# Attention between two feed-forwards on eight cores: the four engine queues written in another order

**Profile.** How to read it: one execution, slowest core, us unless ns; L and a number is a source line. 1 busy time by engine, 2 the same in 40 slices (tenths; PEclk the granted TensorE clock), 3 DMA queues, 4 the chain that set the end, 5 groups by cost and what they waited for, 6 DMA issues and landing times.

```text
span 77.0 us, 1860 instructions; the slowest of 8 cores (75.6 to 77.0 us)
## 1 busy us (share of the span) xinstructions
PE 70.2 (91%) x610; PEld 58.9 (76%) x610; DVE 56.2 (73%) x230; ACT 47.1 (61%) x141; POOL 26.6 (35%) x52
## 2 busy tenths in 40 slices
PE   4986698999989899999999999999999999987970
PEld 4975574867767786795999887798999999867950
DVE  0070876955999949746979999999999393278880
ACT  6104202189596636689889999699599854532200
POOL 5055000379996496654703091120000000055000
DMA  0858999999999610000000000000000000000004
GB/s 6 231 87 231 283 272 323 301 339 353 380 325 285 281 43 0 9 4 0 0 0 4 0 0 9 0 0 4 0 0 9 0 0 0 0 0 9 0 0 136
DMA packets 2793, 7.56 MB, mean 98 GB/s; under 512 B 544, under 2 KB 1376, under 8 KB 2400
## 3 DMA queue, kind: packets, MB, share of 16 engines
q1 hardware_dynamic: 2560, 7.31, 30.8%
q10 hardware_dynamic: 224, 0.13, 0.6%
HBM read 7.18 MB, written 0.26 MB: 97 GB/s over the span
## 4 chain that ended last, share of the span: by engine, by line
PE 81%; DMA 8%; SPq 2%; DVE 2%; ACT 2%; issue 2%; DVEq 0%
PE bank L830 16%; PE bank L976 13%; PE bank L1006 12%; DMA fw<-in_ffn_w 8%; PE bank L1037 8%; PE bank L1052 5%; PE bank L861 5%; PE bank L957 5%; PE bank L942 4%; PE bank L914 3%; PE bank L1055 2%; PE bank L891 2%; SPq L301 2%; PE bank L849 1%; PE bank L837 1%
## 5 line engine op out<-in xcount | busy, mean ns | idle before, releaser
L469 ACT ACTIVATE qb_nope<-qb_nope,low 128x128 f32<-128x128 f32 (+1 forms) x32 | 14.3, 453 | 0.3 <-DVE low L737 0.3
L737 DVE CUSTOM_DVE_ANT_0 qb_nope<-bank,consts 128x128 f32<-128x128 f32 (+1 forms) x32 | 9.8, 350 | 0.5 <-issue 0.5
L372 POOL TENSOR_TENSOR qnat<-qr 128x256 f32<-128x256 f32 x8 | 6.2, 777 | 7.9 <-DVE qr L726 7.9
L478 ACT COPY probT<-bank 128x512 f32<-128x512 f32 x12 | 7.0, 586 | 2.9 <-PE bank L830 2.9
L752 DVE TENSOR_TENSOR qb_nope<-qb_nope,inv 128x512 f32<-128x512 f32 x12 | 8.6, 717 | 0.2
L368 POOL TENSOR_TENSOR qr<-qnat,consts 128x256 f32<-128x256 f32 x8 | 6.6, 821 | 5.9 <-ACT qnat L452 5.9
L452 ACT ACTIVATE qnat<-bank,rms 128x512 f32<-128x512 f32 x8 | 5.5, 685 | 3.3 <-PE bank L976 3.3
L830 PE MATMUL bank<-consts,qb_nope 128*128 128x128 f32 x48 | 7.4, 277 | 0.0
L976 PE MATMUL bank<-wq_hi,qlT 128*128 128x512 f32 x16 | 7.0, 436 | 0.3 <-DVE qlT L681 0.3
L339 POOL TENSOR_SCALAR b_var<-b_mv 128x1 f32<-128x1 f32 x2 | 0.4, 220 | 17.7 <-DVE b_mv L567 17.7
L1037 PE MATMUL bank<-probT,kc 128*64 128x128 f32 x96 | 6.5, 278 | 0.0
(11 more groups left out here) (161 smaller groups left out, 185.4 us busy)
## 6 DMA issues: line engine op xcount, KB each, us to landing
wo_t<-in_wo_t SPq DMA_DIRECT2D x2, 1024.0 KB, 19.8
rotary_raw<-in_rotary SPq DMA_DIRECT2D x1, 1024.0 KB, 12.0
qb_nope<-in_qb_nope SPq DMA_DIRECT2D x2, 384.0 KB, 10.2
qb_nope<-in_qb_nope SPq DMA_DIRECT2D x1, 768.0 KB, 13.7
wk_raw<-in_wk SPq DMA_DIRECT2D x1, 512.0 KB, 9.1
wv_raw<-in_wv SPq DMA_DIRECT2D x1, 512.0 KB, 15.5
qkv_wt<-in_qkv_w SPq DMA_DIRECT2D x1, 320.0 KB, 6.4
x_sb<-in_x SPq DMA_DIRECT2D x1, 256.0 KB, 3.0
```

The lines of the kernel that those rows point to most:

```text
L372: nc.gpsimd.tensor_tensor(qnat[:, n % QBUF, :, KL:KD], qr1[:, n % 2], qr2[:, n % 2], ALU.add).then_inc(rot_ready, 1)
L469: last = nc.scalar.activation(prob[:, n % BUF, part], neg[:, n % BUF, part], ACT.Exp, scale=-1.0, bias=low[:, t, h:h + 1], accum_out=den[: ...
L478: nc.scalar.copy(probT[:, n % BUF, :], probT_ps[:]).then_inc(probT_ready, 1)
L737: last = nc.vector.tensor_tensor_reduce(neg[:, n % BUF, part], score_ps[n % 2][:, part], mask[:, S - width:S], 1.0, BIG, ALU.add, ALU.min, ...
```

**Starting point.**

- median of 3 runs (lowest to highest): 79.36 us (79.08 to 80.5)
- time of the profiled execution: 79.07 us
- its span, slowest core (all cores): 77.0 us (75.6 to 77.0)
- TensorE matmul busy: 70.2 us, 91%
- TensorE weight load busy: 58.9 us, 76%
- VectorE busy: 56.2 us, 73%
- ScalarE busy: 47.1 us, 61%
- GpSimd busy: 26.6 us, 35%
- share of TensorE in the chain that ended last: 81%

**Task.**

```python
x = x + 0.5 * ffn(layernorm(x))     # top-8 gated low-rank branch beside a base product
x = x + attn(layernorm(x))
x = x + 0.5 * ffn(layernorm(x))

def attn(h):                         # 16 heads, 256 tokens, 256 channels
    q = rmsnorm(h @ w_qa.T, g_qa) @ w_qb.T          # 192 latents -> 16 x (128 + 64)
    ckv, k_pe = split(h @ w_kva.T, [64])            # 64 latents and 64 rotary channels
    k_nope, v = split(rmsnorm(ckv, g_kva) @ w_kvb.T) # per head 128 + 128
    q_pe, k_pe = rope(q_pe), rope(k_pe)
    attn = softmax(causal([q_nope, q_pe] @ [k_nope, k_pe].T * 192 ** -0.5))
    return (attn @ v) @ w_o.T

def ffn(x):
    top_v, top_i = top_k(repeat(sigmoid(x @ router_W.T), 2) + biases, 8)
    gating = scatter(top_v, top_i) / sum(top_v) * 8
    return x @ base_W.T + 2 * ((x @ A.T) * gating) @ B.T
```

**Change tried.** Only the dictionary `ORDER` is written anew, from the middle of the first feed-forward to the last one. Every word is still there once, and every wait, load and instruction of a stage is as it was.

```diff
--- before.py
+++ after.py
@@ -63,48 +63,48 @@
 ORDER = {
     "tensor": """
         fill.0.6 fill.0.8 fill.0.13 fill.0.15 fill.0.24 fill.0.2 fill.0.18 fill.0.19 fill.0.11 turn_x_f.0.0
-        fill.0.25 turn_x_f.1.0 route_f.0.0 route_f.1.0 base_f.0.0 base_f.1.0 center.0.0 turn_h_f.0.0
-        turn_h_f.1.0 lora_f.0.0 lora_f.1.0 absorb.0.0 turn_x_q.0.0 absorb.1.0 turn_x_q.1.0 qkv.0.0 qkv.1.0
-        latents.0.0 center.0.1 latents.1.0 absorb.0.1 absorb.1.1 chunk.0.0 absorb.0.2 absorb.1.2 keys.0.0
-        chunk.1.0 absorb.0.3 absorb.1.3 turn_q.0.0 chunk.0.1 scores.0.0 turn_q.1.0 chunk.0.2 keys.1.0 wvo.0.0
-        turn_q.0.1 chunk.0.3 scores.0.1 turn_q.0.2 chunk.1.1 wvo.0.1 scores.0.2 turn_q.0.3 chunk.1.2 scores.0.3
-        turn_q.1.1 turn_p.0.0 scores.1.0 scores.1.1 chunk.1.3 turn_p.0.1 scores.1.2 scores.1.3 turn_q.1.2
-        turn_p.0.2 values.0.0 wvo.0.2 values.0.1 wvo.0.3 turn_p.0.3 scores.1.4 scores.1.5 turn_q.1.3 turn_p.1.0
-        values.0.2 values.0.3 turn_p.1.1 project.0.0 turn_p.1.2 scores.1.6 scores.1.7 turn_p.1.3 values.1.0
+        fill.0.25 turn_x_f.1.0 route_f.0.0 route_f.1.0 base_f.0.0 center.0.0 turn_h_f.0.0 base_f.1.0
+        turn_h_f.1.0 lora_f.0.0 lora_f.1.0 turn_x_q.0.0 absorb.0.0 absorb.1.0 turn_x_q.1.0 qkv.0.0 qkv.1.0
+        latents.0.0 latents.1.0 center.0.1 chunk.0.0 absorb.0.1 absorb.1.1 absorb.0.2 keys.0.0 chunk.1.0
+        absorb.1.2 absorb.0.3 absorb.1.3 turn_q.0.0 chunk.0.1 scores.0.0 turn_q.1.0 chunk.0.2 wvo.0.0 turn_q.0.1
+        keys.1.0 chunk.0.3 scores.0.1 turn_q.0.2 chunk.1.1 wvo.0.1 scores.0.2 turn_q.0.3 chunk.1.2 scores.0.3
+        turn_q.1.1 turn_p.0.0 scores.1.0 chunk.1.3 scores.1.1 turn_p.0.1 turn_q.1.2 scores.1.2 scores.1.3
+        turn_p.0.2 wvo.0.2 wvo.0.3 values.0.0 values.0.1 turn_p.0.3 scores.1.4 scores.1.5 turn_p.1.0 values.0.2
+        values.0.3 turn_p.1.1 turn_q.1.3 project.0.0 turn_p.1.2 scores.1.6 scores.1.7 turn_p.1.3 values.1.0
         values.1.1 values.1.2 turn_p.1.4 project.0.1 turn_p.1.5 values.1.3 values.1.4 values.1.5 turn_p.1.6
         project.1.0 turn_p.1.7 project.1.1 values.1.6 values.1.7 turn_x_b.0.0 project.1.2 project.1.3
-        route_b.0.0 turn_x_b.1.0 route_b.1.0 base_b.1.0 mid.0.0 turn_h_b.0.0 base_b.0.0 keep.0.0 turn_h_b.1.0
+        route_b.0.0 turn_x_b.1.0 route_b.1.0 base_b.1.0 mid.0.0 keep.0.0 turn_h_b.0.0 base_b.0.0 turn_h_b.1.0
         lora_b.0.0 keep.0.3 lora_b.1.0 keep.0.1
     """,
     "scalar": """
         turn_x_f.0.0 turn_x_f.1.0 gate_f.0.0 gate_f.1.0 turn_h_f.0.0 turn_h_f.1.0 turn_x_q.0.0 turn_x_q.1.0
-        absorb.0.0 rotary_w.0.0 rotary_w.0.1 rotary_w.0.2 latents.0.0 squares.0.0 latents.1.0 squares.1.0
-        chunk.0.0 absorb.0.1 absorb.0.2 keys.0.0 rotary_w.0.3 chunk.1.0 absorb.0.3 turn_q.0.0 chunk.0.1
-        turn_q.1.0 chunk.0.2 keys.1.0 wvo.0.0 turn_q.0.1 chunk.0.3 exps.0.0 turn_q.0.2 chunk.1.1 exps.0.1
-        turn_q.0.3 exps.0.2 chunk.1.2 turn_q.1.1 turn_p.0.0 exps.0.3 wvo.0.1 chunk.1.3 turn_p.0.1 exps.1.0
-        turn_q.1.2 turn_p.0.2 exps.1.1 wvo.0.2 wvo.0.3 o.0.0 turn_p.0.3 exps.1.2 turn_q.1.3 turn_p.1.0 exps.1.3
-        turn_p.1.1 o.0.1 turn_p.1.2 exps.1.4 exps.1.5 turn_p.1.3 exps.1.6 turn_p.1.4 exps.1.7 turn_p.1.5 o.1.0
-        turn_p.1.6 o.1.1 turn_p.1.7 o.1.2 o.1.3 turn_x_b.0.0 gate_b.0.0 turn_x_b.1.0 gate_b.1.0 turn_h_b.0.0
-        mid.0.0
+        absorb.0.0 rotary_w.0.0 latents.0.0 squares.0.0 rotary_w.0.1 rotary_w.0.2 squares.1.0 latents.1.0
+        chunk.0.0 rotary_w.0.3 keys.0.0 absorb.0.1 chunk.1.0 absorb.0.2 absorb.0.3 turn_q.0.0 chunk.0.1
+        turn_q.1.0 chunk.0.2 turn_q.0.1 keys.1.0 chunk.0.3 exps.0.0 turn_q.0.2 wvo.0.0 chunk.1.1 exps.0.1
+        turn_q.0.3 chunk.1.2 exps.0.2 turn_q.1.1 turn_p.0.0 wvo.0.1 exps.0.3 turn_q.1.2 turn_p.0.1 exps.1.0
+        turn_p.0.2 exps.1.1 chunk.1.3 wvo.0.2 o.0.0 wvo.0.3 turn_p.0.3 exps.1.2 turn_p.1.0 exps.1.3 turn_p.1.1
+        turn_q.1.3 exps.1.4 o.0.1 turn_p.1.2 exps.1.5 turn_p.1.3 exps.1.6 turn_p.1.4 turn_p.1.5 o.1.0 exps.1.7
+        turn_p.1.6 o.1.1 turn_p.1.7 o.1.2 o.1.3 turn_x_b.0.0 gate_b.0.0 turn_x_b.1.0 gate_b.1.0 mid.0.0
+        turn_h_b.0.0
     """,
     "vector": """
         norm_f.0.0 norm_f.0.1 norm_f.1.0 norm_f.1.1 shift_f.0.0 shift_f.1.0 gate_f.0.0 gate_f.0.1 gate_f.0.2
         gate_f.1.0 gate_f.0.3 gate_f.1.1 gate_f.0.4 gate_f.0.5 gate_f.1.2 gate_f.0.6 gate_f.1.3 gate_f.1.4
-        gate_f.1.5 gate_f.1.6 center.0.0 add_f.0.0 norm_q.0.0 add_f.1.0 norm_q.0.1 pair.0.0 gains.0.0 norm_q.1.0
-        norm_q.1.1 absorb.0.0 raw.0.0 raw.1.0 latents.0.0 center.0.1 key_rotary.0.0 keys.0.0 latents.1.0
-        rotate.0.0 absorb.0.1 absorb.0.2 key_rotary.1.0 keys.1.0 rotate.1.0 absorb.0.3 rotate.0.1 keys_low.0.0
-        turn_q.1.0 scores.0.0 rotate.0.2 keys_low.1.0 rotate.0.3 scores.0.1 rotate.1.1 invert.0.0 wvo.0.0
-        scores.0.2 scale_p.0.0 invert.0.1 scores.0.3 scale_p.0.1 invert.0.2 scores.1.0 turn_q.1.1 scores.1.1
-        rotate.1.2 scale_p.0.2 invert.0.3 scale_p.0.3 scores.1.2 wvo.0.1 invert.1.0 scale_p.1.0 scores.1.3
-        turn_q.1.2 rotate.1.3 wvo.0.2 o.0.0 invert.1.1 scale_p.1.1 scores.1.4 wvo.0.3 turn_q.1.3 invert.1.2
-        scale_p.1.2 scores.1.5 invert.1.3 scale_p.1.3 o.0.1 scores.1.6 invert.1.4 scores.1.7 scale_p.1.4
-        invert.1.5 scale_p.1.5 invert.1.6 add_p.0.0 scale_p.1.6 invert.1.7 scale_p.1.7 o.1.0 norm_b.0.0 o.1.1
-        o.1.2 norm_b.0.1 o.1.3 add_p.1.0 norm_b.1.0 gate_b.0.0 norm_b.1.1 gate_b.0.1 gate_b.0.2 gate_b.0.3
+        gate_f.1.5 gate_f.1.6 gains.0.0 add_f.0.0 add_f.1.0 center.0.0 norm_q.0.0 norm_q.0.1 norm_q.1.0
+        norm_q.1.1 raw.0.0 absorb.0.0 pair.0.0 raw.1.0 latents.0.0 key_rotary.0.0 keys.0.0 center.0.1
+        latents.1.0 key_rotary.1.0 rotate.0.0 keys.1.0 absorb.0.1 keys_low.0.0 absorb.0.2 rotate.1.0 absorb.0.3
+        rotate.0.1 turn_q.1.0 rotate.0.2 scores.0.0 keys_low.1.0 scores.0.1 rotate.0.3 invert.0.0 scale_p.0.0
+        scores.0.2 rotate.1.1 wvo.0.0 scores.0.3 invert.0.1 rotate.1.2 scale_p.0.1 scores.1.0 turn_q.1.1 wvo.0.1
+        scores.1.1 invert.0.2 invert.0.3 scale_p.0.2 scores.1.2 invert.1.0 scale_p.0.3 scale_p.1.0 scores.1.3
+        turn_q.1.2 wvo.0.2 rotate.1.3 invert.1.1 o.0.0 scale_p.1.1 wvo.0.3 scores.1.4 invert.1.2 scale_p.1.2
+        turn_q.1.3 scores.1.5 invert.1.3 scale_p.1.3 o.0.1 invert.1.4 scale_p.1.4 scores.1.6 scores.1.7
+        invert.1.5 scale_p.1.5 invert.1.6 add_p.0.0 scale_p.1.6 o.1.0 invert.1.7 scale_p.1.7 norm_b.0.0 o.1.1
+        norm_b.0.1 o.1.2 o.1.3 add_p.1.0 norm_b.1.0 gate_b.0.0 norm_b.1.1 gate_b.0.1 gate_b.0.2 gate_b.0.3
         gate_b.0.4 gate_b.0.5 gate_b.0.6 gate_b.1.0 gate_b.1.1 gate_b.1.2 gate_b.1.3 gate_b.1.4 gate_b.1.5
         base_add.0.0 gate_mid.0.0 gate_b.1.6 add_b.0.0 add_b.1.0
     """,
     "gpsimd": """
-        norm_f.0.0 norm_f.1.0 norm_q.0.0 norm_q.1.0 rotary_w.0.0 rotary_w.0.1 rms.0.0 rotary_w.0.2 rms.1.0
+        norm_f.0.0 norm_f.1.0 norm_q.0.0 norm_q.1.0 rotary_w.0.0 rms.0.0 rotary_w.0.1 rotary_w.0.2 rms.1.0
         rotate.0.0 rotate.1.0 rotary_w.0.3 rotate.0.1 rotate.0.2 rotate.0.3 rotate.1.1 rotate.1.2 rotate.1.3
         norm_b.0.0 norm_b.1.0
     """,
```

**Outcome.** The kernel now needs 1.8% more time.

| | before | after |
|---|---|---|
| median of 4 runs (lowest to highest) | 79.22 us (78.9 to 80.5) | 80.43 us (80.05 to 80.93) |
| ratio after / before, 95% interval | | 1.0175 (1.012 to 1.023) |
| time of the profiled execution | 79.07 us | 80.93 us |
| its span, slowest core (all cores) | 77.0 us (75.6 to 77.0) | 79.0 us (75.8 to 79.0) |
| mean of the eight cores' spans | 76.25 us | 77.25 us |

The new order is slower by 1.75%. Of the 2.0 us between the two spans 0.7 us is busy time of TensorE and the rest is idle time.

A forecast was written before the change was run, and what follows sets the result against it. TensorE was taken to bound the kernel. Idle time of 0.35 + 0.36 + 0.31 = 1.02 us, less about 0.2 us, gave a gain of about 0.8 us, from 79.36 to 78.5 us (range 77.6 to 79.6).

The forecast's parts named there:

- I take off about 0.2 us for a new wait where the first chunk no longer has absorption work ahead of it.: At the first chunk, without absorption work ahead of it, a new TensorE wait was to cost about 0.2 us.
- The product of the low-rank branch (0.35 us): At 12.33 us, TensorE's 0.35 us wait for ScalarE's copy was to be hidden by the second base product.
- The query product of tile 1 (0.36 us): At 22.91 us, TensorE's 0.30 us wait for VectorE's latents was to go, with 0.06 us beside it.
- The query transposes (0.31 us): At 25.75 us, 0.31 us of idle time was to go, the first chunk being evicted about a microsecond earlier.
- The way to the other side: From 45 to 60 us, VectorE waiting for ScalarE could stop TensorE twice, 0.6 us each, giving about 79.8 us.

**Why the prediction was wrong.**

It said 78.5 us, faster by 0.8 us; measured were 80.43 us against 79.22, slower by 1.75%.

**The main cause was not in the sum.** On VectorE's queue the change moves the sum of the two weight halves from ahead of tile 1's statistics to between the two copies of the raw latents. There it meets GpSimd's subtraction of 1.26 us, takes 1.47 to 1.56 us on seven cores of eight instead of 0.49 us, and TensorE, which had no idle time from 14 to 20 us, waits 1.67 to 1.75 us for the second copy. That lengthens the path from the qkv product to TensorE's position 212 (a place among its recorded instructions, waits included, counted from 0) by 1.61 us in the mean, against 1.00 us for the whole span. With the sum alone put back the wait was 0.36 us on all cores; with the sum moved late in the old order (and the tile's copy and the absorption subtraction exchanged), TensorE waited 0.82 to 1.34 us, the way from the qkv product to the query transposes grew from 10.20 to 11.51 us, and the time was 1.016 of the old one (0.997 to 1.035). The kernel after took 11.55 us for that way. So by the traces the late sum is enough to bring the loss. Putting it back alone did not undo the loss: the way fell only to 11.19 us, since a second wait, ahead of the query transposes, grew. The 0.36 us that stay are, by the rows and not by a run of their own, a smaller cost of TensorE's new queue, which no longer has a product between the transposes of the two tiles' raw latents. With the sum and one absorption group put back the ratio was 1.0002 (0.9923 to 1.0081), and the absorption group alone left the path from the qkv product to the query transposes as it was (11.59 against 11.55 us).

**"I take off about 0.2 us for a new wait where the first chunk no longer has absorption work ahead of it."** This is the term that failed. At the first chunk no wait came. The new wait stood two stages earlier in TensorE's queue, at the transposes of tile 1's raw latents, and was 1.67 to 1.75 us on seven cores of eight. The absorption work that was taken from ahead of the chunk could not have filled it, as it stands behind these transposes in both orders. The step followed TensorE's queue and did not ask which VectorE stages the new queue puts ahead of each result that TensorE takes.

**The product of the low-rank branch (0.35 us).** The wait is gone: the second base product stands between the transpose and that product, and where each of the eight cores had waited 0.17 to 0.51 us for this transpose or the product behind it, none does now. But nothing came of it. From the first base product to the qkv product TensorE took 6.70 us in the mean, before it 6.69 us; what took up the time is not shown.

**The query product of tile 1 (0.36 us).** The wait of 0.30 us is gone. It had been there on two cores of eight only, a mean of 0.08 us (in a second trace of the same kernel on four cores of seven, 0.16 us): a term read on the slowest core was booked for all.

**The query transposes (0.31 us).** The idle time should have vanished, since the first chunk is evicted earlier. It rose from 0.11 to 0.72 us in the mean. Its releaser in the profile was "issue", that is nothing that the profile shows, and to book it as a wait for the chunk's eviction had no ground in the rows. On the slowest core of the kernel after, the queries that are transposed were written by 25.67 us and the first weight load ran at 26.39 us, but its matmul only at 27.91 us. So it waits for no result. It is best explained by TensorE's instructions themselves. Wherever it appears it stands at the same position, 443, and the first transposition's matmul starts 0.8 to 1.7 us after a 16 KB packet of the instruction queue has landed, in the midst of the weight loads (after, slowest core: landed at 26.49 us, restart at 27.91). With 32 more instructions at the start of the queue the gap was gone and the packet early. The Trainium skill, "Runtime: NRT & Kernel Launch", section "Instruction fetch mechanics", says that each engine's instructions are refilled in blocks of 16 KiB by a DMA queue of its own, and that the cost of a block is mostly hidden. That the packets are of 16,384 bytes the trace confirms; that the cost is hidden it confirms for the later four packets, behind which no such gap stands, and not for the first, with up to 1.45 us here.

How the two waits go together is fitted to the traces, not tested. Of the positions tried, the packet's start follows position 212 most evenly in all eight traces, that with the padding included: 4.8 to 5.6 us behind it in the medians of the cores, where at position 196 they spread from 5.7 to 8.7. If the block is asked for there, the packet's delay, its landing and the restart set a least time from 212 to 443 while the weights load: 7.1 to 9.0 us on the cores that show the gap. Then a delay ahead of 212, such as the main wait, pushes back all that follows, and work saved behind it is not won. One thing does not fit well. With the sum alone put back position 212 came 1.16 us sooner behind the qkv product, but the packet followed 5.6 us behind it instead of 4.9, and the query transposes came only 0.36 us sooner. Why that stretch was 0.5 us longer than in the kernel before with the sum alone put back, and 0.3 us longer with the absorption group put back as well, stays open.

**The way to the other side** was looked for from 45 to 60 us, where VectorE is nearly full. Nothing happened there: TensorE was busy 15.00 of 15.00 us, and from the query transposes on the new order took 51.06 us against 51.54. That is no clear gain of the new order, as the old order with the late sum took 51.25 us and the new one without the second wait 51.58 us. With both waits gone, in the kernel with 32 more instructions, the way from the qkv product to the end was 61.58 us against 61.75 and 61.91 us in two traces of the kernel before: of the 0.8 us that was forecast, 0.2 to 0.3 us is seen. That a wait put by reordering into VectorE's queue stops TensorE was the right kind of fear, in the wrong stage.

**What to carry to other kernels.**

When a queue is written anew, go through the waits of the busiest engine and ask, for each result that it takes, which stages of the producing queue now stand ahead of it, and what their neighbours on GpSimd do at that moment; a duration read where nothing long ran on GpSimd (0.49 us) doesn't hold where the instruction meets a subtraction there (1.47 us). Look also at what the busiest engine itself did between two results of the same producer: with the product between them gone, 0.36 us came to light. Read a wait on all cores before booking it. An idle time released by "issue" is not the change's to win; see whether it stands at a fixed place in the instruction stream and behind a packet of the instruction queue.

**What was not expected of the hardware.**

- A VectorE sum of 128x352 with both inputs in SBUF took 0.49 to 0.51 us away from GpSimd's subtraction of 1.26 us and 1.47 to 1.56 us where that had started just before it, on seven cores of eight. Where the sum started 0.02 to 0.04 us first, on two cores of another trace, it was GpSimd's subtraction that took longer, 1.60 to 1.63 us.
- TensorE stood up to 1.45 us (1.99 us on one core with the weight sum put back) at one fixed place of its queue during the weight loads, and ran on 0.8 to 1.7 us after the landing of a 16 KB instruction packet, with the weight load ahead of the matmul already done; the later four packets of the same queue led to no such gap.
- Eight one-column fp32 matmuls, recorded as 16, took 1.84 to 2.13 us on five cores and 3.41 us on three others.
